# Attention of a vision-tower kernel: relative positions in one PSUM bank, first heads' values in the other

## What was changed

- The position product of a tile is one product of 511 columns into bank 4. The table is laid out as three chunks of 171 columns that begin 170 apart, so neighbouring chunks share a column (the table has equal columns there); the copy out reads 3 x 171 values with these overlaps and writes 513 values instead of 514. The store to DRAM moves 513 values a row.
- The values of heads 0 to 3 are summed in bank 5, first for query half 0, then for half 1, with 2, 2, 1, 2 and 3 key blocks in tiles g = 23 to 27 (before: 2 in each). The first half is copied out by ScalarE at tile 25, the second at tile 27.
- Scores alternate between the two pairs of banks in all tiles. A score waits for the bias addition of the tile two before it.
- `flip` waits for ScalarE's copy before block 0 and for VectorE's copy before block 3, instead of for both before block 0.

```diff
+CHUNK, CHUNKS = 171, 3
+POSW = (CHUNK - 1) * (CHUNKS - 1) + CHUNK
...
-    SUMMING = range(G4 * NT + LATE, G4 * NT + LATE + NT)
-    score_pair = lambda g: 0 if SUMMING[0] - 1 <= g <= SUMMING[-1] + 1 else g % 2
-    last_in_pair = [max([e for e in range(g) if score_pair(e) == score_pair(g)], default=None) for g in range(NG)]
+    FIRST_SUM = G4 * NT + LATE
+    SUMMING = {FIRST_SUM: (0, 1), FIRST_SUM + 1: (2, 3), FIRST_SUM + 2: (4,), FIRST_SUM + 3: (5, 6), FIRST_SUM + 4: (7, 8, 9)}
+    SUMMED = {NT: 0, 2 * NT: 1}
+    score_pair = lambda g: g % 2
...
+        POS_BANK, SUM_BANK = 4, 5
+
+        def spread_position(r):
+
+            row = s.bank[POS_BANK][0:r, 0:POSW]
+            return bass.AP(row.tensor, row.offset, [row.ap[0], [CHUNK - 1, CHUNKS], [1, CHUNK]])
+
+        def position_row(g):
+            r = TILES[g % NT][1]
+            return pos[0:r, g % RT, 0:L].rearrange("p (c n) -> p c n", c=CHUNKS), spread_position(r)
...
-                        sp.dma_start(s.shear[x, 0:r, L - 1 - REACH:L - 1 - REACH + PADL],
-                                     pos[0:r, g % RT, :]).then_inc(stored[x], 16)
+                        sp.dma_start(s.shear[x, 0:r, L - 1 - REACH:L - 1 - REACH + L],
+                                     pos[0:r, g % RT, 0:L]).then_inc(stored[x], 16)
...
-                    for w in range(2):
-                        mm = pe.matmul(pairs[2][w][0:r, 0:HALF], qpos[:, h, i0:i0 + r],
-                                       table[:, w * HALF:w * HALF + HALF], start=True, stop=True)
-                    mm.then_inc(pos_done, 1)
+                    pe.matmul(s.bank[POS_BANK][0:r, 0:POSW], qpos[:, h, i0:i0 + r], table[:, 0:POSW],
+                              start=True, stop=True).then_inc(pos_done, 1)
...
-                    if last_in_pair[g] is not None:
-                        pe.wait_ge(biased, b * NG + last_in_pair[g] + 1)
-                    if g == SUMMING[-1] + 2:
-                        pe.wait_ge(values_out, b * 4 + 2)
+                    if g >= 2:
+                        pe.wait_ge(biased, b * NG + g - 1)
...
-                    if g >= 1:
-                        pe.wait_ge(put_a, b * NG + g)
-                        pe.wait_ge(put_d, b * NG + g)
                     for jb in range(NT):
+                        if g >= 1 and jb in (0, 3):
+                            pe.wait_ge(put_d if jb else put_a, b * NG + g)
...
-                def values(hg, w, jb, tiles, score_tile):
+                def values(hg, w, jb, tiles):
 
+                    out = pairs[1][w] if hg else s.bank[SUM_BANK]
                     if jb == 0:
                         pe.wait_ge(put_a, b * NG + tiles)
                         pe.wait_ge(put_d, b * NG + tiles)
-                        pe.wait_ge(biased, b * NG + score_tile + 1)
+                        if hg:
+                            pe.wait_ge(biased, b * NG + NG)
+                        elif w:
+                            pe.wait_ge(values_out, b * 4 + 1)
...
-                    act.copy(halves(pos[:, g % RT, :])[0:TILES[g % NT][1]], psum2(2, TILES[g % NT][1])).then_inc(pos_out_a, 1)
+                    act.copy(*position_row(g)).then_inc(pos_out_a, 1)
...
-                    if g == SUMMING[-1]:
-                        values_copy(0, 0)
-                        values_copy(0, 1)
+                    for n in SUMMING.get(g, ()):
+                        if n + 1 in SUMMED:
+                            values_copy(0, SUMMED[n + 1])
...
-                    r = TILES[g % NT][1]
-                    dve.tensor_copy(halves(pos[:, g % RT, :])[0:r], psum2(2, r)).then_inc(pos_out_d, 1)
+                    dve.tensor_copy(*position_row(g)).then_inc(pos_out_d, 1)
```

More of the change, by code:

```diff
@@ L37 @@
 REACH = 256
-BASW = 2 * REACH + 2
+CHUNK, CHUNKS = 171, 3
+POSW = (CHUNK - 1) * (CHUNKS - 1) + CHUNK
 H2, DH2 = 12, 16
@@ L567, in attention_phase @@
         wq, wk, wv, wqpos, wo = s.wq, s.wk, s.wv, s.wqpos, s.wo
-        table = sb("table", [3 * NPOS, PADL], BF16)
+        table = sb("table", [3 * NPOS, POSW + 1], BF16)
         h1 = sb("h1", [DC + 1, 2, PADL])
@@ L757, in values @@
                         h = hg * G4 + k
-                        mm = pe.matmul(pairs[1][w][VW * k:VW * k + VW, 0:HALF], v[0:rows, jb, VW * h:VW * h + VW],
+                        mm = pe.matmul(out[VW * k:VW * k + VW, 0:HALF], v[0:rows, jb, VW * h:VW * h + VW],
                                        probsT[0:rows, slot(h), jb, w * HALF:w * HALF + HALF],
@@ L794, in early_product @@
                         wait_position_out(NG)
+                    elif n == 0:
+                        pe.wait_ge(values_out, b * 4 + 2)
                     product(b + 1, n, early_pair(n, False), windows=(w,))
@@ L804, in image @@
                         position(g + AHEAD)
-                    if g in SUMMING:
-                        for n in range(2 * (g - SUMMING[0]), 2 * (g - SUMMING[0]) + 2):
-                            values(0, n // NT, n % NT, G4 * NT, SUMMING[0] - 2)
+                    for n in SUMMING.get(g, ()):
+                        values(0, n // NT, n % NT, G4 * NT)
                     for w in range(2):
@@ L818, in image @@
                 for jb in range(NT):
-                    values(1, 0, jb, NG - 2, NG - 1)
+                    values(1, 0, jb, NG - 2)
                 flip(NG - 1)
@@ L822, in image @@
                 for jb in range(NT):
-                    values(1, 1, jb, NG, NG - 1)
+                    values(1, 1, jb, NG)
                 project(1)
@@ L890, in values_copy @@
                     act.wait_ge(values_done, b * 4 + hg * 2 + w + 1)
-                    act.copy(on[:, hg, w * HALF:w * HALF + HALF], pairs[1][w][:, 0:HALF]).then_inc(values_out, 1)
+                    out = pairs[1][w] if hg else s.bank[SUM_BANK]
+                    act.copy(on[:, hg, w * HALF:w * HALF + HALF], out[:, 0:HALF]).then_inc(values_out, 1)
                 for n in range(EARLY, NP):
@@ L2353, in program @@
         s.wqpos, s.wo = room(DC + 1, 2, H1 * NPOS), room(128, 2, D)
-        s.raw_table, s.m_w2 = room(3 * NPOS, PADL), room(128, FF1 // 128, D)
+        s.raw_table, s.m_w2 = room(3 * NPOS, POSW + 1), room(128, FF1 // 128, D)
         embed_phase(nc, s)
@@ L2376, in position_table @@
     near = (np.abs(d)[None] <= width[:, None]).astype(np.float32)
[L2377 to L2380, removed]
+    whole = np.concatenate([near, near * np.sign(d)])
+    starts = [CHUNK * c for c in range(CHUNKS)]
+    assert CHUNK * CHUNKS == L and all((whole[:, k] == whole[:, k - 1]).all() for k in starts[1:])
+    t = np.zeros((3, NPOS, POSW + 1), np.float32)
+    for c, k in enumerate(starts):
+        t[:, :, (CHUNK - 1) * c:(CHUNK - 1) * c + CHUNK] = whole[:, k:k + CHUNK]
+    return t.reshape(3 * NPOS, POSW + 1)
 def layouts(i):
```

## What the kernel has to compute

```python
q = (h1 @ wq).reshape(b, l, H, DK)
k = (h1 @ wk).reshape(b, l, H, DK)
v = (h1 @ wv).reshape(b, l, H, DV)
basis = _rel_basis(l, N_POS)
...
qw = jnp.einsum('bihd,hdn->bihn', q, w_pos)
qr = jnp.einsum('bihn,ijn->bhij', qw, basis)
...
bias = (qr + uk + vr) * scale
scores = jnp.einsum('bihd,bjhd->bhij', q, k) * scale + bias
attn = jax.nn.softmax(scores, axis=-1)
out = jnp.einsum('bhij,bjhd->bihd', attn, v)
```

## Where the time went without the edit

| what | value |
|---|---|
| time, median of 3 runs (lowest, highest) | 997.32 us (993.51, 999.99) |
| profiled execution: span | 993.9 us |
| TensorE matmuls busy | 890.0 us (90%) |
| VectorE busy | 728.3 us (73%) |
| ScalarE busy | 647.6 us (65%) |
| GpSimd busy | 141.7 us (14%) |
| four images of attention, roughly 343 to 706 us of the span | 363 us |
| position products L714 | 320 of 286 ns mean |
| positions out, ScalarE L872 / VectorE L1003 | 92 of 587 ns mean / 68 |

### Profiler output for the unedited kernel

The page is one execution under the profiler, slowest core; times in us unless marked ns, Lnnn a source line. Parts: engine busy times, 40 slices in busy tenths (PEclk is TensorE's granted clock), DMA queues, the critical chain, the costliest instruction groups (busy, mean ns, idle before and its releaser), DMA issues. The chain is left out here.

```text
span 993.9 us, 20032 instructions
## 1 busy us (share of the span) xinstructions
PE 890.0 (90%) x6459; PEld 787.2 (79%) x6459; DVE 728.3 (73%) x1703; ACT 647.6 (65%) x1218; POOL 141.7 (14%) x204
## 2 busy tenths in 40 slices
PE   5999999999998789898989898899699996799996
PEld 5899999999986577667766776676498875799995
DVE  6899979979944597569757965787567335687785
ACT  4765857757824597669767975897554321876862
POOL 1000000000001043304430432144400000000000
PEclk9999999999997899999999999999889999699998
DMA  8003110169931597259715961697210021442201
GB/s 274 22 23 99 38 33 0 37 105 139 138 58 41 154 278 233 59 155 285 221 51 172 291 202 47 196 273 214 66 43 1 14 84 32 134 147 91 78 2 63
DMA packets 83801, 114.11 MB, mean 115 GB/s; under 512 B 12271, under 2 KB 44476, under 8 KB 83724
## 3 DMA queue, kind: packets, MB, share of 16 engines
q1 hardware_dynamic: 82636, 112.39, 41.8%
q10 hardware_dynamic: 1088, 0.79, 0.2%
HBM read 62.31 MB, written 47.67 MB: 111 GB/s over the span
## 5 line engine op out<-in xcount | busy, mean ns | idle before, releaser
L427 PE MATMUL psum<-w,feat 128*128 128x192 f32 x912 | 160.3, 331 | 13.9 <-ACT feat L357 10.1
L427 PEld LDWEIGHTS psum<-w,feat 128*128 128x128 f32 x912 | 149.1, 192 | 14.7 <-issue 11.4
L656 POOL TENSOR_SCALAR a_scores<-a_scores,a_inv 112x514 f32<-112x514 f32 (+1 forms) x160 | 112.6, 705 | 269.5 <-DVE a_inv L1028 269.2
L1013 DVE CUSTOM_DVE_ANT_0 a_scores<-psum,a_bias 112x514 f32<-112x514 f32 (+1 forms) x160 | 110.0, 688 | 46.2 <-PE psum L732 37.7
L885 ACT ACTIVATE a_scores<-a_scores,a_least 112x514 f32<-112x514 f32 (+1 forms) x160 | 116.7, 729 | 9.8 <-DVE a_least L1013 9.2
L745 PE MATMUL psum<-ident,a_scores 112*112 112x112 f32 (+1 forms) x800 | 99.4, 255 | 19.8 <-DVE a_probsT L1023 14.5
L445 PE MATMUL psum<-w_parts,parts 128*128 128x384 f32 x368 | 112.8, 371 | 3.3 <-DVE parts L232 2.8
L357 ACT ACTIVATE feat<-turn 128x1024 f32<-128x1024 f32 (+1 forms) x60 | 58.4, 974 | 85.2 <-DVE turn L215 53.9
L745 PEld LDWEIGHTS psum<-ident,a_scores 112*112 112x112 f32 (+1 forms) x800 | 74.7, 133 | 41.7 <-issue 19.7
L732 PE MATMUL psum<-a_kh,a_q 128*112 128x258 f32 (+1 forms) x320 | 99.1, 331 | 1.0 <-DVE a_least L1013 1.0
L447 PE MATMUL psum<-w_parts,parts 128*128 128x192 f32 x384 | 96.5, 251 | 0.0
(11 more groups left out here) (298 smaller groups left out, 1819.0 us busy)
## 6 DMA issues: line engine op xcount, KB each, us to landing
shear<-a_pos SPq DMA_DIRECT2D x128, 224.9 KB, 3.9
a_bias<-shear SPq DMA_DIRECT2D x128, 224.4 KB, 3.9
shear<-zero SPq DMA_DIRECT2D x20, 448.9 KB, 18.1
e_fc<-in_e_fc_dram SPq DMA_DIRECT2D x16, 384.0 KB, 3.9
x<-in_xT_dram SPq DMA_DIRECT2D x20, 256.0 KB, 3.0
e_proj<-in_e_proj_dram SPq DMA_DIRECT2D x8, 576.0 KB, 5.6
shear<-a_pos SPq DMA_DIRECT2D x32, 130.5 KB
a_bias<-shear SPq DMA_DIRECT2D x32, 130.3 KB
```

Of the source, the lines that this page charges most:

```text
L427: mm = pe.matmul(sums[m][:, 0:D], feat[:, r, j, 0, 128 * m:128 * m + 128], w[:, k, :], start=begins, stop=ends)
L656: pool.tensor_scalar(row, row, inv[0:TILES[g % NT][1], g % TT:g % TT + 1], 1.0, ALU.mult, ALU.mult).then_inc(weighed, 1)
L1013: dve.tensor_tensor_reduce(halves(scores[0:r, g % TT, 0:PADL]), psum2(score_pair(g), r), halves(bias[0:r, g % MR, :]), -1.0 / 8, BIG, ALU. ...
```

## Timing with the edit

The kernel needs nearly the same time, 0.46% less.

| | before | after |
|---|---|---|
| time, median of 20 runs | 998.09 us | 994.74 us |
| ratio after / before | | 0.9954, 95% interval 0.9932 to 0.9975 |
| profiled execution: span | 993.9 us | 993.1 us |
| first bias addition of image 1 to last of image 4 | 354.99 us | 351.42 us |
| first bias addition of the third image to that of the fourth | 97.61 us | 96.52 us |

The kernel is faster by 0.46%, or 4.6 us by the ratio (2.5 to 6.8 us by the interval). The ratio leaves out runs that were over 1.5% above the fastest of their kernel (one before took 1273.9 us), and the plain medians lie 3.4 us apart. All times of stretches here are between starts of VectorE's bias additions, one for each tile, as the timeline lists them.

A forecast was written before the change was run, and what follows sets the result against it. Three engines and the transfers bound plain tiles, TensorE alone the summing. Savings of 2 us (score waits), 1 (transposes) and 1 (wide product) made 4 us together: 993.5 us against 997.3, range 985 to 1001.

The forecast's parts named there:

- Three engines near their limit in the plain tiles: Plain tiles: of 17.0 us TensorE busy 16.0, VectorE 15.9, ScalarE 16.2; in the summing TensorE alone limits, 14.6 of 15.0.
- A score's wait of 0.24 us at the start of the summing: Entering the summing, a score waits 0.24 us for the bias addition; same on leaving: 0.5 us an image, 2 in four.
- Transposes held by VectorE's copy: Plain tiles: 0.4 us of waits in 12 tiles, 5 us at most over 160; counted as 1, ScalarE being busiest.
- One wide position product in place of two: After position products: may save 0.03 us each, counting only where TensorE limits, some 30 of 160 tiles: 1 us.
- The other side: Position copies out of PSUM slow by 0.06 us for each of 160: 10 us, less the 4, giving 1003 us.
- the likeliest case: Whole kernel: a time within 1% of before, chance 0.76; faster by over 1% had 0.17, slower by over 1% 0.07.

## Looking back

### Why the prediction was right, and where a term was mis-sized

The kernel got 4.6 us faster (ratio 0.9954, 0.9932 to 0.9975), and the forecast was 4 us, 993.5 (997.3 less 4 is 993.3; the difference is rounding) against a measured 994.7 from a kernel before at 998.1. The main cause is the split of the transposes' wait: each tile's transposes now start once ScalarE has emptied the first of their two PSUM banks, and wait for VectorE and the second bank only before the fourth block. With this alone in the old kernel, an image of attention took 96.9 us against 97.6 before and 96.5 with the whole change; with it alone taken out of the new kernel, 97.2. (For the 96.9 and the 97.2 the first ten tiles are taken from another image of the same execution, as the clock fell in the third; as they ran, these images took 97.4 and 98.1 us.) So it carries 0.70 to 0.75 of the 1.09 us that an image gained. Of the rest, 0.19 us are the second pair of banks for the scores and 0.03 the wide product; some 0.15 us were not taken apart.

Three images at 1.09 us make 3.3 us; the last image adds 0.38 us in tiles 29 to 39 and 0.20 in the summing, 3.9 us together. That is inside the interval of the timed runs, 2.5 to 6.8 us. In the two profiled executions the whole attention differs by 3.6 us, which does not measure the 3.9 again: tiles 10 to 22, which vary from one execution to the next in the first and the last image, lost 0.5 us in the first and gained 1.3 us in the last, and 1.1 us went to dips of the clock in the new kernel's first two images.

Point by point:

- *Three engines near their limit in the plain tiles, TensorE alone in the summing.* It held. Tiles 10 to 22 gained 0.13 us of 17.03, though 0.7 us of idle before transposes went away there, and inside the summing TensorE went on back to back.
- *A score's wait of 0.24 us at the start of the summing, and as much again at its end: 2 us in four images.* The first half was right, and the second was not there: the kernel before has four such waits, 1.0 us in all, one at the start of each summing and none at its end. With the scores put back on one pair of banks the summing took 14.47 us in place of 14.25 and the wait was back at 0.25 us; the whole image lost 0.19 us. The free bank let the score start 0.58 us earlier, but then the transposes' weight load waited 0.29 us for GpSimd, and 0.22 us of the lead were left. In four images this part is worth 0.8 to 1.2 us (0.19 an image when taken out of the new kernel; 0.30 in the summing with the whole change except the split waits, where the other parts are in it).
- *Transposes held by VectorE's copy: 5 us at most, counted as 1.* This is the mis-sized term, and its bound was wrong too. The 5 us were scaled up from 12 plain tiles in which the wait was 0.4 us, and then cut to 1 because ScalarE is the busiest engine there. But most of the wait sits elsewhere: over the whole kernel before it is 14.5 us, some 6 of them in the first ten tiles of the images and 5 in tiles 29 to 39, where it was 1.6 us an image in four waits of up to 0.5. The part is worth about 0.7 us an image: 0.3 in tiles 29 to 39, 0.16 on the way to the next image and 0.23 before tile 22. That is some 2.5 us in four images (the last has no way to a next one), not 1.
- *One wide position product in place of two: 0.03 us a tile, 1 us in all.* No row stood behind the 0.03, and it brought almost nothing in the images: with two products in the one bank an image took 96.55 us against 96.52. From the position product to the next work it is 0.31 us with one product and 0.32 with two, for nearly the same columns (511 against 514). The Trainium skill, "TensorE: Matmul & The Clock Gate", "Back-to-back issue gap", gives the gap behind an isolated matmul at the full clock as the columns over 2.4 GHz plus 2.5 ns. By this, as an estimate, one product would take 0.215 us and two 0.219. The trace agrees that the two hardly differ; the time itself is 0.1 us longer in the trace, and the measurement counts.
- *The other side: the copies of the positions get slower, 1003 us.* They did not. ScalarE's took 587 ns before and after, VectorE's 684 and 683 ns.

So two terms came out too large by some 2 us together and one too small by about 1.5, and that the sum of 4 us came near is luck in part. The range (985 to 1001) and the likeliest case (within 1%) did not depend on it.

In tiles 29 to 39 the four removed waits, 1.6 us, brought less than 0.1 us. Behind two of them the next image's products waited 0.3 us each for VectorE's subtraction, and the transposes themselves took up to 0.15 us longer, as the fourth waited for the second bank. The 0.3 us that the stretch gained came mostly from two other groups of transposes, which now began 0.13 and 0.08 us closer behind the scores and had shown no idle time before. A removed wait is worth what the next one in line allows, and a wait can cost without a row of idle.

What stays open: in the timed runs the five kernels (new, and four variants) lie between 992.2 and 994.7 us, and no interval tells one from another. That the split waits are the main part of the gain in the attention is shown by the traces, in the stretches and waits that moved with it and only with it, and not by the times. Whether the wide product also gains something once, ahead of the first image, stays open too: there the profiled executions of the three kernels with one product were 1.2 to 3.5 us earlier than the three with two, but the timed runs with two products in the new kernel were not slower (992.2 us against 994.7).

### What to carry to other kernels

Where one group of instructions fills several PSUM banks that different engines empty, put each wait in front of the first instruction that needs it. Here this was worth 0.7 us of an image of 97.6, and no stretch of the compared image got longer by it. Before scaling a wait up from one stretch, read its total over the whole kernel (14.5 us here) and find the stretches where it is dense. Then follow the order behind it: of the wait's 1.6 us in one stretch less than 0.1 came back as time, since the work behind it waited for VectorE. Freeing a bank pays only for the waits that the bank caused, so look up what the same engine waits for next; here it was GpSimd, which took about half of the 0.58 us lead.

### What was not expected of the hardware

Nearly the same code outside the attention differs between single executions by more than the change is worth. From the start to the first bias addition and from the last one to the end, six profiled executions spent 637.7 to 643.3 us in all. Of what was changed, only the first ten tiles' position products and the transposes of the last tiles lie there. The granted clock goes with it. Windows of the kernel before, in the first image's products and after the attention:

```profile
329.00:334.00 5.00, 4.76 (x14) 3.78 (x15) 3.44 (x6) 1.75 (x3) 0.00 (x0) 0.50 0.86 250
698.40:993.90 295.50, 254.91 (x1901) 234.38 (x1899) 186.06 (x456) 155.86 (x314) 10.55 (x23) 0.93 0.21 63
```

and of the kernel after, in the same stretches:

```profile
329.00:334.00 5.00, 4.18 (x18) 2.88 (x19) 4.13 (x7) 2.71 (x5) 0.00 (x0) 1.00 0.85 253
692.60:993.10 300.50, 260.45 (x1901) 238.08 (x1900) 185.50 (x456) 155.65 (x314) 10.61 (x23) 0.91 0.20 62
```

In the first stretch, after a wait of TensorE of 4.29 us for a copy of positions, the kernel before ran at a granted clock of 0.50, the lower level of 1.2 GHz, and four products took 1.92 us; after the change the wait was 2.56 us, the clock was at its full level, and they took 1.03 us. With two position products in the new kernel the same place had a wait of 4.32 us and products of 1.92 us again, yet that kernel had the shortest span of all, 988.2 us. All six profiled executions fall into two groups here: with one wide product the wait was 2.42 to 3.33 us and the first bias addition came at 340.5 to 341.2 us, with two products the wait was 4.29 to 4.60 us and it came at 342.4 to 344.0. That is 1.2 to 3.5 us once in a launch. Whether the wide product does it is not shown by one profiled execution of each kernel. After the attention it went the other way, 295.5 us at a mean of 0.93 before and 300.5 us at 0.91 after. This is why the spans of the two profiles differ by 0.8 us only, while the attention is 3.6 us shorter.

Inside the attention the same shows in small: tiles 0 to 10 of the first image after took 15.97 us at a mean clock of 0.89, against 15.39 in the third at the full clock. And VectorE's copies of positions sometimes wait for the store to DRAM of four tiles earlier, 0.80 and 0.53 us in the last image before, not at all there after; tiles 10 to 22 of that image took 18.23 and 16.89 us, 17.08 to 17.34 in three of the four variants, and 16.89 in the fourth. With the old copies and stores and only the waits split it was 17.34, 0.9 us less with the same copies. In the first image the same tiles took 17.25 to 18.25 us over the six, and longest in the new kernel. These stretches were therefore left out of the comparison.
